# A language-model tower on one core: expert stages entered in four pieces through eight PSUM banks, and the first taps' products placed behind the recurrence

### Which function is being tuned?

```python
# 32 experts, top 1
idx = argmax(xf @ router_w.T + router_b)
h = relu(einsum('nd,ndh->nh', xf, W1[idx]) + b1[idx]); out = relu(einsum('nh,nhd->nd', h, W2[idx]) + b2[idx])
# each of 4 state-space layers (u: layer norm of the running sum)
K = 2.0 * real(einsum('hn,hnl->hl', Cd, exp(dtA[:, :, None] * arange(Lq))))
y = irfft(rfft(u, n=n) * rfft(K, n=n), n=n)[..., :Lq]        # a causal convolution
z1, z2 = split(Wout @ gelu(y + D * u) + bout); h = h + z1 * sigmoid(z2)
# 8 experts, top 2
topk_vals, topk_idx = top_k(x_flat @ Wg + bg + bias, 2); topk_w = softmax(topk_vals)
y = einsum('teh,ehd->ted', relu(einsum('td,edh->teh', x_flat, W1) + b1), W2) + b2
out = sum over the two experts of topk_w * y
```

### What was edited?

Three parts. In a state-space layer TensorE waits before the tap products for one more semaphore count, given by a `nop` of VectorE behind the recurrence (`re_out` is renamed `states_out` and counts 5 a layer instead of 4). On the way into each expert stage the normalised tensor is made in four pieces with a signal each, and the transposes use eight banks in place of two; the waits on the copies between them go. In the second stage two small VectorE operations (`sel`, the bias row of `wg32`) move ahead into the last layer, the hidden product 0 goes ahead of the gates' products, and hidden product 1 ahead of the transposes of the logits.

```diff
@@ scalar engine, both expert stages (x96; the same for x65)
-                A(x96[0:64, 8 * k + 4:8 * k + 8, :], ps[0:64, 1, :], ACT.Copy).then_inc(s["x_out"], 1)
+                A(x96[0:64, 8 * k + 4:8 * k + 8, :], ps[0:64, 2 * k + 1, :], ACT.Copy).then_inc(s["x_out"], 1)
@@ tensor engine, first expert stage
-            pe.wait_ge(s["ln_out"], 3)
             for k in range(8):
-                if k >= 2:
-                    pe.wait_ge(s["x_out"] if k % 2 else s["rw_out"], k // 2 if k % 2 else k // 2 + 1)
+                if k % 2 == 0:
+                    pe.wait_ge(s["ln_out"], 3 + k // 2)
+                if k == 7:
+                    pe.wait_ge(s["rw_out"], 1)
                 for t in range(4):
-                    ins = pe.transpose(ps[0:64, k % 2, P * t:P * t + P], xn[:, 4 * k + t], ident)
+                    ins = pe.transpose(ps[0:64, k, P * t:P * t + P], xn[:, 4 * k + t], ident)
                 ins.then_inc(s["x_ps"], 1)
@@ tensor engine, a layer
                 pe.wait_ge(s["xa_out"], l * 4 + 4)
-                pe.wait_ge(s["re_out"], l * 4 + 4)
+                pe.wait_ge(s["states_out"], l * 5 + 5)
                 pe.wait_ge(s["t0_in"], l * 16 + 16)
@@ tensor engine, second expert stage
-            pe.wait_ge(s["ln_out"], 5)
             pe.wait_ge(s["us_out"], 2)
             for k in range(8):
-                if k >= 2:
-                    pe.wait_ge(s["x_out"] if k % 2 else s["rw_out"], 12 + k // 2 if k % 2 else 5 + k // 2)
+                if k % 2 == 0:
+                    pe.wait_ge(s["ln_out"], 8 + k // 2)
                 for t in range(4):
-                    ins = pe.transpose(ps[0:64, k % 2, P * t:P * t + P], xn1[:, 4 * k + t], ident)
+                    ins = pe.transpose(ps[0:64, k, P * t:P * t + P], xn1[:, 4 * k + t], ident)
                 ins.then_inc(s["x_ps"], 1)
+            pe.wait_ge(s["mask_ready"], 3)
+            pe.wait_ge(s["s_in"], S4_IN + 16 * 7)
+            pe.wait_ge(s["rw_out"], 6)
+            hidden(0)
             pe.wait_ge(s["rw_out"], 9)
             pe.wait_ge(s["x_out"], 16)
-            pe.wait_ge(s["mask_ready"], 3)
-            pe.wait_ge(s["s_in"], S4_IN + 16 * 7)
             for c in range(8):
                 ins = mm(ps[32 * (c % 4):32 * (c % 4) + 32, 3 + c // 4, :], wg32,
...
+            hidden(1)
             pe.wait_ge(s["lgt_out"], 4)
...
-            for n in range(12):
+            for n in range(2, 12):
                 hidden(n)
@@ vector engine, first expert stage
-            for b in range(B):
-                ins = TT(xn.rearrange("p (i b) d -> p i b d", b=B)[:, :, b, :], xc[:, 8 * b:8 * b + 8],
-                         bc(lnw[:, 4, 8 * b:8 * b + 8], D), ALU.mult)
-            ins.then_inc(s["ln_out"], 1)
+            for r in range(4):
+                TT(xn[:, 8 * r:8 * r + 8].rearrange("p (i b) d -> p i b d", b=B),
+                   xc.rearrange("p (b i) d -> p i b d", b=B)[:, 2 * r:2 * r + 2],
+                   lnw[:, 4].rearrange("p (b i a) -> p i b a", b=B, a=1)[:, 2 * r:2 * r + 2].broadcast_to([P, 2, B, D]),
+                   ALU.mult).then_inc(s["ln_out"], 1)
             for k in range(4):
                 v.wait_ge(s["x_ps"], 2 * k + 1)
-                TC(x96[0:64, 8 * k:8 * k + 4, :].rearrange("p t q -> p (t q)"), ps[0:64, 0, :])\
+                TC(x96[0:64, 8 * k:8 * k + 4, :].rearrange("p t q -> p (t q)"), ps[0:64, 2 * k, :])\
                     .then_inc(s["rw_out"], 1)
@@ vector engine, a layer
                     TT(xi[:, 0], xi[:, 0], m4[:, 3, 0:128], ALU.subtract)
                     O(TT(xi[:, 1], xi[:, 1], m4[:, 2, 0:128], ALU.add))
+                v.nop().then_inc(s["states_out"], 1)
@@ vector engine, the last layer
+                    v.wait_ge(s["s_in"], S4_IN + 16 * 7)
+                    v.wait_ge(s["cleared"], 4)
+                    TC(sel[0:24], bc(selr, P))
+                    TT(wg32[64:65, 0:E1], bgx[64:65, 0], bgx[64:65, 1], ALU.add).then_inc(s["mask_ready"], 1)
                     v.wait_ge(s["mean_ps"], l + 1)
@@ vector engine, second expert stage
-            TT(xn1, xc4, bc(lnw[:, 4], D), ALU.mult).then_inc(s["ln_out"], 1)
-            v.wait_ge(s["s_in"], S4_IN + 16 * 7)
-            v.wait_ge(s["cleared"], 4)
-            TC(sel[0:24], bc(selr, P))
-            TT(wg32[64:65, 0:E1], bgx[64:65, 0], bgx[64:65, 1], ALU.add).then_inc(s["mask_ready"], 1)
+            for r in range(4):
+                c = slice(8 * r, 8 * r + 8)
+                TT(xn1[:, c], xc4[:, c], bc(lnw[:, 4, c], D), ALU.mult).then_inc(s["ln_out"], 1)
```

More of the change, by code:

```diff
@@ L293, in tower_kernel @@
             "x4_out_d t1_ps yy_out t2_ps yt_out_a yt_out_d gl_ready gt_ps mean_ps mean_out "
-            "uu_ready re_out yy_out_a cleared "
+            "uu_ready states_out yy_out_a cleared "
             "gates_ps cmt_out hh_ps hid_out bc_ps hw_out w2_ps fx_out ft_ps parts_ready ct_ps ct_out_a ct_out_d "
@@ L865, in _ @@
                 act.wait_ge(s["x_ps"], 8 + 2 * k + 2)
-                A(x65[0:64, 8 * k + 4:8 * k + 8, :], ps[0:64, 1, :], ACT.Copy).then_inc(s["x_out"], 1)
+                A(x65[0:64, 8 * k + 4:8 * k + 8, :], ps[0:64, 2 * k + 1, :], ACT.Copy).then_inc(s["x_out"], 1)
             act.wait_ge(s["gates_ps"], 2)
@@ L1187, in _ @@
             pe.wait_ge(s["lt_out"], 1)
-            pe.wait_ge(s["ln_out"], 4)
+            pe.wait_ge(s["ln_out"], 7)
             mm(ps[:, 0, 0:32], turn, lnw[:, 5]).then_inc(s["turn_ps"], 1)
@@ L1318, in _ @@
                     .then_inc(s["turn_ps"], 1)
-            pe.wait_ge(s["ln_out"], 5)
             pe.wait_ge(s["us_out"], 2)
             for k in range(8):
-                if k >= 2:
-                    pe.wait_ge(s["x_out"] if k % 2 else s["rw_out"], 12 + k // 2 if k % 2 else 5 + k // 2)
+                if k % 2 == 0:
+                    pe.wait_ge(s["ln_out"], 8 + k // 2)
                 for t in range(4):
-                    ins = pe.transpose(ps[0:64, k % 2, P * t:P * t + P], xn1[:, 4 * k + t], ident)
+                    ins = pe.transpose(ps[0:64, k, P * t:P * t + P], xn1[:, 4 * k + t], ident)
                 ins.then_inc(s["x_ps"], 1)
-            pe.wait_ge(s["rw_out"], 9)
-            pe.wait_ge(s["x_out"], 16)
-            pe.wait_ge(s["mask_ready"], 3)
-            pe.wait_ge(s["s_in"], S4_IN + 16 * 7)
[L1333 to L1339, removed]
-                for b in range(B):
-                    ins = pe.transpose(ps[:, 5 + r, P * b:P * b + P], lgt1[:, r, P * b:P * b + P], ident)
-            ins.then_inc(s["gates_ps"], 1)
             def hidden(n):
@@ L1349, in hidden @@
                     .then_inc(s["hh_ps"], 1)
-            for n in range(12):
+            pe.wait_ge(s["mask_ready"], 3)
+            pe.wait_ge(s["s_in"], S4_IN + 16 * 7)
+            pe.wait_ge(s["rw_out"], 6)
+            hidden(0)
+            pe.wait_ge(s["rw_out"], 9)
+            pe.wait_ge(s["x_out"], 16)
+            for c in range(8):
+                ins = mm(ps[32 * (c % 4):32 * (c % 4) + 32, 3 + c // 4, :], wg32,
+                         x65[0:65, 4 * c:4 * c + 4, :].rearrange("p t q -> p (t q)"))
+                if c % 4 == 3:
+                    ins.then_inc(s["gates_ps"], 1)
+            hidden(1)
+            pe.wait_ge(s["lgt_out"], 4)
+            for r in range(2):
+                for b in range(B):
+                    ins = pe.transpose(ps[:, 5 + r, P * b:P * b + P], lgt1[:, r, P * b:P * b + P], ident)
+            ins.then_inc(s["gates_ps"], 1)
+            for n in range(2, 12):
                 hidden(n)
@@ L1964, in real @@
                     TC(xa[64 * hp:64 * hp + 64, 0, :, hh:hh + 16, :], src.rearrange("p h (i b) -> p i h b", i=7))\
-                        .then_inc(s["re_out"], 1)
+                        .then_inc(s["states_out"], 1)
                 if past(l):
@@ L1975, in step @@
                 real(3)
-                v.wait_ge(s["re_out"], l * 4 + 4)
+                v.wait_ge(s["states_out"], l * 5 + 4)
                 v.wait_ge(s["xa_out"], l * 4 + 4)
@@ L2052, in _ @@
             rstd(11)
-            TT(xn1, xc4, bc(lnw[:, 4], D), ALU.mult).then_inc(s["ln_out"], 1)
-            v.wait_ge(s["s_in"], S4_IN + 16 * 7)
-            v.wait_ge(s["cleared"], 4)
-            TC(sel[0:24], bc(selr, P))
-            TT(wg32[64:65, 0:E1], bgx[64:65, 0], bgx[64:65, 1], ALU.add).then_inc(s["mask_ready"], 1)
+            for r in range(4):
+                c = slice(8 * r, 8 * r + 8)
+                TT(xn1[:, c], xc4[:, c], bc(lnw[:, 4, c], D), ALU.mult).then_inc(s["ln_out"], 1)
             for k in range(4):
                 v.wait_ge(s["x_ps"], 8 + 2 * k + 1)
-                TC(x65[0:64, 8 * k:8 * k + 4, :].rearrange("p t q -> p (t q)"), ps[0:64, 0, :])\
+                TC(x65[0:64, 8 * k:8 * k + 4, :].rearrange("p t q -> p (t q)"), ps[0:64, 2 * k, :])\
                     .then_inc(s["rw_out"], 1)
```

### What did one profiled run look like?

How to read it: one execution, slowest core, us unless ns; L and a number is a source line. 1 busy time by engine, 2 the same in 40 slices (tenths; PEclk the granted TensorE clock), 3 DMA queues, 4 the chain that set the end, 5 groups by cost and what they waited for, 6 DMA issues and landing times. The chain is left out here.

```text
span 1081.0 us, 11979 instructions
## 1 busy us (share of the span) xinstructions
PE 711.6 (66%) x4639; PEld 367.6 (34%) x4639; DVE 814.5 (75%) x1123; ACT 622.8 (58%) x560; POOL 8.1 (1%) x12
## 2 busy tenths in 40 slices
PE   5521226669557576557699399448485766599998
PEld 2410112233223232223433243336455464343332
DVE  6789799799889989997545644796959696654445
ACT  5759499999999999996141142124142333153441
POOL 0000000000000000000000000000000002000000
PEclk9565568679878877878799789779787887789999
DMA  8886812323142232323200300949476541000000
GB/s 282 289 327 234 294 39 78 102 95 105 62 147 86 96 109 82 118 85 115 54 1 0 156 0 1 306 161 293 175 239 228 197 115 22 0 1 1 10 10 19
DMA packets 74265, 127.95 MB, mean 118 GB/s; under 512 B 24352, under 2 KB 58912, under 8 KB 70632
## 3 DMA queue, kind: packets, MB, share of 16 engines
q1 hardware_dynamic: 74216, 127.29, 35.2%
HBM read 92.26 MB, written 35.01 MB: 118 GB/s over the span
## 5 line engine op out<-in xcount | busy, mean ns | idle before, releaser
L906 PE MATMUL ps<-big 128*32 128x128 f32 (+8 forms) x1192 | 251.7, 481 | 15.8 <-DVE big L1948 8.2
L1661 DVE TENSOR_TENSOR big<-big 128x4096 f32<-128x4096 f32 x32 | 140.2, 4420 | 15.9 <-ACT big L681 10.1
L906 PEld LDWEIGHTS ps<-big 128*32 128x32 f32 (+7 forms) x1192 | 102.8, 174 | 145.1 <-issue 83.1
L674 ACT ACTIVATE big<-work,lnw,prm 128x1024 f32<-128x1024 f32 x128 | 146.7, 1228 | 0.4
L906 PE MATMUL ps<-big,amp 128*64 128x512 f32 x512 | 123.5, 638 | 0.0
L681 ACT ACTIVATE big<-big,cst 128x8192 f32<-128x8192 f32 x16 | 114.0, 7127 | 2.0 <-DVE big L1651 1.9
L906 PE MATMUL ps<-pos,cf 128*32 128x128 f32 x512 | 27.2, 345 | 118.1 <-ACT pos L690 117.8
L906 PE MATMUL ps<-work 128*64 128x512 f32 (+2 forms) x192 | 69.9, 685 | 48.8 <-DVE work L1455 28.9
L1648 DVE TENSOR_SCALAR big<-work,prm 128x1024 int32<-128x1024 f32 x128 | 94.0, 808 | 0.6
L875 ACT ACTIVATE big<-ps,big 128x512 f32<-128x512 f32 x64 | 43.7, 687 | 55.9 <-PE ps L906 55.3
L2115 DVE TENSOR_TENSOR big<-big,ps 128x512 f32<-128x512 f32 x64 | 42.8, 686 | 41.3 <-PE ps L906 41.3
(11 more groups left out here) (343 smaller groups left out, 1058.6 us busy)
## 6 DMA issues: line engine op xcount, KB each, us to landing
mode_tables_t<-big SPq DMA_DIRECT2D x16, 1024.0 KB, 5.4
pos<-mode_tables_t SPq DMA_DIRECT2D x32, 512.0 KB, 3.5
mode_tables<-pos SPq DMA_DIRECT2D x32, 512.0 KB, 2.6
big<-mode_tables_t SPq DMA_DIRECT2D x4, 4096.0 KB, 13.4
big<-mode_tables SPq DMA_DIRECT2D x4, 4096.0 KB, 12.2
big<-taps SPq DMA_DIRECT2D x4, 4096.0 KB, 26.9
pos<-rates_and_turns SPq DMA_DIRECT2D x16, 512.0 KB, 7.6
big<-rates_and_turns SPq DMA_DIRECT2D x4, 2048.0 KB, 13.7
```

The costliest lines, as they stand in the source:

```text
L674: ins = A(eb[p][:, j, sc], xq[:, j], ACT.Exp, scale=prm[:, b, st + j, 9 + sc:10 + sc], bias=lsw[:, sc:sc + 1])
L906: return pe.matmul(out, lhsT, rhs, start=start, stop=stop)
L1661: TT(w, w, q, ALU.mult).then_inc(par["mul_done"][p], 1)
```

### What were the times without the change?

| what | value |
| --- | --- |
| time, median of 3 runs | 1082.28 us (1079.4 to 1085.71) |
| the profiled execution | 1083.15 us, its span 1081.0 us |
| busy: PE, DVE, ACT | 711.6 us (66%), 814.5 us (75%), 622.8 us (58%) |
| mean granted TensorE clock | 0.81 of full speed |
| four state-space layers | about 688 to 930 us of the span |
| way into the first expert stage | 600.3 to 610.0 us |
| way into the second | 943.6 to 953.6 us |
| tap products (L1234) | 4 x 128 records, median 274 ns each |
| state products (L1242) | 4 x 128 records, median 421 ns each |

### What was expected?

The prediction took the end as set by VectorE's recurrence in the state-space layers and TensorE's wait for the whole normalised tensor before both expert stages. Layers 5 plus experts 4 gave 9 us off 1082.3: 1073.5 us, range 1068 to 1079.

### Faster or slower?

New time over old: 0.9926, so faster.

| | before | after |
| --- | --- | --- |
| time, median of 20 runs each | 1083.98 us (1077.17 to 1086.47) | 1074.40 us (1069.98 to 1080.10) |
| ratio, 95% interval | | 0.9926 (0.9912 to 0.9940) |
| profiled execution, its span | 1083.15 us, 1081.0 us | 1074.26 us, 1071.8 us |
| mean granted TensorE clock | 0.814 | 0.821 |

A forecast was written before the change was run, and what follows sets the result against it.

The forecast's parts named there:

- The total: Whole kernel: 9 us of 1082.3 gained, to 1073.5 us; faster by over 0.5% at chance 0.72.
- Expert stages, 4 us: Ways into both expert stages: earlier transposes and fewer hand-offs give 2 us each, hidden products filling waits included; together 4.
- the two causes named: Expert stages: transposes start 1.8 and 1.6 us earlier; work of 6.37 and 6.90 us loses some two-bank hand-offs.
- Freed in the layers, about 10 us: State-space layers: tap products moved behind the recurrence free VectorE 2.1 to 2.9 us a layer, about 10 in four.
- Given back in the layers, 1.3 us a layer, 5 in all remaining: State-space layers: moved tap products cost 1.3 us a layer behind the recurrence, so 5 us in all remain.
- half of the contention would move: Behind the recurrence: four VectorE multiplications read the same state buffer, so half the contention follows the tap products.
- A warmer clock helps the products behind: State-space layers: tap products warm TensorE's clock for the state products behind, slowed by cold clock before; no separate size.
- The slower outcome, 1084 us, if the contention followed in full at a low clock: State-space layers: 4 us more per layer against 2.5 freed, ending at 1084 us with little from the experts.
- The two conditions: State-space layers: contention follows in full, and the clock stays low through the tap products and the first states.

### Why the total came out as forecast, and one of its two terms did not

The main cause of the gain is the new way into the two expert stages, and the larger part of that is the early start. TensorE transposes the first quarter of the normalised tensor 0.75 us after VectorE begins on it, where it waited 2.56 us for the whole; with the eight banks, the first stage's logits come 1.7 us earlier by that. The expert part alone made the kernel 5.6 us faster (ratio 0.9948, 0.9932 to 0.9964; in a second comparison 0.9941). With TensorE held back until the whole tensor was there, and all the rest of the expert part in place, 1.7 us were left (0.9984, 0.9968 to 1.0001).

- *The total.* Forecast 9 us faster, 1073.5 us in a range of 1068 to 1079. Measured 1074.4 us, ratio 0.9926. This was right, in part by luck: the expert stages gave more than forecast and the layers less, and the two errors pull against each other. With the expert part alone the kernel took 1076.8 us, inside the range as well.
- *Expert stages, 4 us.* The mechanism was right and the size was low. 2 us each were forecast; the traces show 2.56 and 3.17. In the first stage, 1.7 us stand at the router's products; the rest appears behind them, between the logits and the first expert (16.4 us against 17.2), where the first six expert products took 2.74 us at a mean clock of 1.00 instead of 3.57 at 0.77. The forecast did not price that. In the second stage 2.2 us stand at the logits, and 1.0 came from what the forecast did not price: ScalarE gets its first hidden products earlier, and VectorE then waits 0.29 us for the exponential instead of 1.33. That 1.0 comes from the moved hidden products: it was there without the early start too. Of the two causes named, the early start was worth more in all: without it the first stage only went from 85.40 to 84.99 us, and with it to 82.86. At the first logits, though, the two are about equal, 0.8 us for the banks and 0.9 for the early start, since the transposes that start 1.8 us earlier take 0.9 longer, at a lower mean clock (0.55 against 0.65). The other 1.2 us go with the clock of the first expert products.
- *Freed in the layers, about 10 us.* Right. Beside the tap products the first recurrence step took, in the kernel before, 3.9 to 4.7 us, behind them 1.78. Over four layers the recurrences became 9.5 us shorter.
- *Given back in the layers, 1.3 us a layer, 5 in all remaining.* This term was mis-sized, and it is the step that failed. 2.3 us a layer come back: in the traces the stretch from the end of the recurrence to the last gelu grew from 46.7 to 56.0 us over four layers. The layer part alone gave a ratio of 1.0007 (0.9988 to 1.0026), so nothing like 5 us. The argument was that half of the contention would move. Three quarters moved: the fourth set of states was ready 1.8 us later in a layer (11.4 us after the recurrence against 9.64), of 2.4 freed. The other 0.6 us a layer goes with TensorE's clock. Through with the tap products and two of the four groups of state products, TensorE waited 1.8 to 2.5 us for VectorE, where it waited 1.1 to 1.5 with the tap products in their old place; at least one of the last two groups then ran at 0.50 and took 1.94 us instead of 1.08 in 12 of 16 layers, and in 5 of 16 in the old place.
- *A warmer clock helps the products behind.* Forecast as a partial credit. It did help the first two groups (2.28 us for 64 against 3.64), but those were not what ended last. With the contention removed by packed weights, the late place was as fast as the early one: 1070.8 and 1071.9 us.
- *The slower outcome, 1084 us, if the contention followed in full at a low clock.* The two conditions did not come together. The clock rose within the tap products, which took 5.2 to 6.2 us and not 7.3, and the first states' products ran at 1.00. Before the rise VectorE was slowed little: its four multiplications took 2.7 us in the mean of 16 layers (2.45 to 3.55) where they take 2.23. Once the clock was up, single operations of 0.62 us took up to 2.48. So most of what followed did so at the high clock.

What the contention is: TensorE's strided weight loads. With the same number of products, in the early place, at the same clock and beside DMA engines as busy as before, but with weights that lie side by side, every first step took 1.78 us and the kernel 1071.9 us, 11 us less than before. That run multiplied other data, so it prices the stride and is no replacement.

Open: whether the layer part adds up to 2 us to the expert part. Side by side the whole change took 1074.3 us and the expert part alone 1075.7, with overlapping intervals; the sums over the layers are the same (99.5 us with the tap products in the old place, 99.3 in the new, in the mean). The whole change gave 0.9926, 0.9923 and once 0.9893, each time a little more than the expert part alone (0.9948, 0.9941), while the layer part alone gave 1.0007; no run explains the difference. Why the sharing is dear at the high clock was not tried beyond the stride, and forward-read moving operands were not run.

### What carries over to other kernels?

When a tensor is made by one engine and consumed tile by tile by another, signal it in pieces: the consumer starts earlier, even if its own work gets no shorter, or a little longer at a clock that has not risen yet. Ask what is left at the next link of the chain; here 0.9 of 1.8 us were, and the clock of the stage behind gave the rest. Before an operation is moved away from one that it slows, ask what it will stand beside in the new place; here it stood beside the next link of the same chain and gave back 9.3 of 9.5 us. Price the cause of a slowdown before moving its victim: here weights that a load reads side by side were worth 11 us, and the move nothing that could be measured. What it would cost to lay them out so was not tried.

### What did the runs show of the hardware?

TensorE's weight loads with a step of 64 floats slowed VectorE's two-input operations on other addresses: 128x256 elements took up to 2.50 us where they take 0.42, and 64x448 up to 2.48 instead of 0.62. That was at a granted clock of 0.9 to 1.0. At 0.50 it was much less: the worst of four multiplications of 128x448 took 1.14 us instead of 0.62, most 0.62 to 0.9. With packed weights nothing was slowed at either clock. The loads' own records, before and with packed weights in the early place (all at the high clock):

```profile
L1234 PEld LDWEIGHTS ps<-big x512: 133/188/289, 708.8 to 885.6; 128*32 128x32 f32 x171
```

```profile
L1234 PEld LDWEIGHTS ps<-big x512: 106/110/111, 711.2 to 877.7; 128*32 128x32 f32 x171
```

And at a granted clock of 0.50 in the late place, fourth layer, strided (the whole change) and packed:

```profile
L1234 PEld LDWEIGHTS ps<-big x73: 144/173/244, 887.7 to 891.3; 128*32 128x32 f32 x73
L1234 PEld LDWEIGHTS ps<-big x68: 127/177/177, 886.2 to 889.5; 128*32 128x32 f32 x68
```

Columns are the least, median and longest in ns. At the high clock a strided load took a median of 188 ns and a packed one 110, and the spread is gone. At 0.50 both took about 175: there the stride cost the load nothing, and there VectorE was slowed least.

The Trainium skill, "SBUF — State Buffer", section "Who interferes with whom", says that only the port pair that VectorE shares with GpSimd causes contention and that TensorE never waits on anyone. Here GpSimd was idle (0.00 us busy in the stretches shown), and VectorE was slowed by TensorE up to six times. On this the page and the measurement differ, and the measurement decides. Whether TensorE waited as well is not shown: 128 strided products took 3.9 to 4.1 us at the high clock and packed ones 3.70, which the longer loads may account for alone. The same page, section "Specifications (TRN2)", states that SBUF lines have 16 bytes and that full bandwidth wants two hits per line. By that, a step of 64 floats finds each float on a line of its own; the trace agrees at the high clock, where such loads took 188 instead of 110 ns, and shows no such cost at 0.50.
